# New order on the five engines in the second layer: weight map beside the row transform, statistics inside the column transform, mean additions between the square copies

### Which function is being tuned?

```python
x = x + _L0_conv_ref(_gn(x), ...)
x = x + _L1_conv_ref(_gn(x), ...)

def _L1_conv_ref(x, w1, b1, gn_gamma, gn_beta, w_dw, b_dw, w_pw, b_pw, w_fp, b_fp):
    gx = x.reshape(bg, cg, h, w)
    x_h = gx.mean(axis=3, keepdims=True); x_w = gx.mean(axis=2, keepdims=True)
    hw = einsum('oc,bcln->boln', w1, concat([x_h, x_w^T])) + b1
    gated = gx * sigmoid(hw[:, :, :h]) * sigmoid(hw[:, :, h:]^T)
    mu, var = gated.mean(axis=(-2, -1)), gated.var(axis=(-2, -1))
    x1 = (gated - mu) / sqrt(var + EPS) * gn_gamma + gn_beta
    dw = depthwise 3x3 conv(gx, w_dw) + b_dw
    x2 = einsum('oc,bchw->bohw', w_pw, dw) + b_pw
    fm = abs(rfft2(gx, norm='ortho')).mean(axis=-1)
    fmap = _bilinear_resize(fm, h, w)
    freq_feat = fmap * w_fp.sum(axis=1) + b_fp
    s1 = softmax(x1.mean(axis=(-2, -1))); s2 = softmax(x2.mean(axis=(-2, -1)))
    wts = einsum('bc,bchw->bhw', s1, x2) + einsum('bc,bchw->bhw', s2, x1)
    return gx * sigmoid(wts[:, None] + freq_feat)
```

### What was edited?

All of it is order, with three exceptions that come with it: the constant of the weight map moves from PSUM bank 7 to bank 6, the map's way back into `ROWS` takes 4 DMAs for each part instead of 8, and `add_low` is split in two halves.

- PE: `weight_map` and `constant` run behind the row transform, ahead of the column transform; `stats` of the next tile behind the second quarter of the column transform; `gate` and three `turn_fill` ahead of `frequency_turn`, one more ahead of `frequency_map`.
- DVE: `weights` between the two halves of `add_low`; the constant and the weight map ahead of the squares; variance, normalisation and `gate_input` between the second and the third square; the frequency map ahead of `logits`.
- ACT: `gate_stats` and `gate_softmax` first; `front` ahead of the spectrum; the four mean additions of the tile before behind one square each; `gate` ahead of the roots; `frequencies` inside `turned`.
- POOL: the power of the gate ahead of the halves.
- SP: part 0 of the map goes out, then the four stores of the tile before, then part 0 comes back, then part 1 out and back.

```diff
@@ -321,7 +321,7 @@
         scalar_spectrum = steps("scalar_spectrum", [f"b{k}" for k in range(4)] + ["nyq"]
                                 + [f"d{k}" for k in range(4)] + ["root0", "root1", "gsum", "fm"])
         vector_spectrum = steps("vector_spectrum", ["nyq"] + [f"d{k}" for k in range(4)] + ["sum0", "sum1"])
-        tensor_back = steps("tensor_back", ["gsum", "wmap", "fmap"] + [f"arg{q}" for q in range(4)])
+        tensor_back = steps("tensor_back", ["wmap", "gsum", "fmap"] + [f"arg{q}" for q in range(4)])
         vector_back = steps("vector_back", ["wmap", "fmap", "mean"] + [f"mul{q}" for q in range(4)])
         scalar_back = steps("scalar_back", [f"sig{q}" for q in range(4)] + [f"mean{q}" for q in range(4)])
         map_stored = sem("map_parts_stored")
@@ -407,18 +407,17 @@
             def map_out(i, m):
 
                 sp.wait_ge(vector_back.sem, vector_back.at(i, ("wmap", "fmap")[m]))
+                sp.dma_start(map_turn[m].rearrange("h g p w -> (h g) (p w)"), MAP[:, m]).then_inc(map_stored, 16)
+
+            def map_in(i, m):
+
                 if m == 0:
                     sp.wait_ge(scalar_spectrum.sem, scalar_spectrum.at(i, "gsum"))
-                sp.dma_start(map_turn[m].rearrange("h g p w -> (h g) (p w)"), MAP[:, m]).then_inc(map_stored, 16)
-
-            def map_in(i, m):
-
                 sp.wait_ge(map_stored, 16 * (2 * i + 1 + m))
                 for j in range(4):
                     r = 32 * j + NG * (1 + m)
-                    for p in range(2):
-                        sp.dma_start(ROWS[r:r + NG, p, :].rearrange("g (h w) -> g h w", w=W),
-                                     map_turn[m, 8 * j:8 * j + 8, :, p].rearrange("h g w -> g h w")).then_inc(mapl, 16)
+                    sp.dma_start(ROWS[r:r + NG].rearrange("g p (h w) -> g p h w", w=W),
+                                 map_turn[m, 8 * j:8 * j + 8].rearrange("h g p w -> g p h w")).then_inc(mapl, 16)
 
             def store_quarter(i, q):
 
@@ -431,11 +430,13 @@
                 if load:
                     load_low(i + 2, u)
                     load_x(i + 2)
-                for m in range(2):
-                    map_out(i, m)
-                    map_in(i, m)
-                for q in range(4):
-                    store_quarter(i, q)
+                map_out(i, 0)
+                if begun(i - 1):
+                    for q in range(4):
+                        store_quarter(i - 1, q)
+                map_in(i, 0)
+                map_out(i, 1)
+                map_in(i, 1)
 
             for u in range(2):
                 load_low(u, u)
@@ -448,6 +449,8 @@
             period(NT - 2, 0, load=False)
             period(NT - 1, 1, load=False)
             for q in range(4):
+                store_quarter(NT - 1, q)
+            for q in range(4):
 
                 sp.wait_ge(stored[q], 16 * NT)
 
@@ -483,14 +486,14 @@
 
                 if begun(i - 1):
                     pool.wait_ge(vector_front.sem, vector_front.at(i - 1, "cat"))
+                if not first:
+                    pool.wait_ge(vector_gate.sem, vector_gate.at(i - 1, "gvar"))
+                    pool.tensor_tensor(SM[:, 6:7], SM[:, 4:5], POWER, op=ALU.pow).then_inc(pool_gate.done("rstd"), 1)
                 rows = X[u].rearrange("p (k h s w) -> p k h s w", k=2, s=2, w=64)
                 for s in range(2):
                     pool.wait_ge(vector_front.sem, vector_front.at(i, f"add{2 * s + 1}"))
                     pool.tensor_tensor(TR[:, 1024 * s:1024 * s + 1024].rearrange("p (h w) -> p h w", w=64), rows[:, 0, :, s],
                                        rows[:, 1, :, s], op=ALU.add).then_inc(pool_front.done(f"half{s}"), 1)
-                if not first:
-                    pool.wait_ge(vector_gate.sem, vector_gate.at(i - 1, "gvar"))
-                    pool.tensor_tensor(SM[:, 6:7], SM[:, 4:5], POWER, op=ALU.pow).then_inc(pool_gate.done("rstd"), 1)
                 n = 1024
                 for k in range(5):
                     pool.wait_ge(pool_front.sem, pool_front.at(i, f"col{k - 1}" if k else "half1"))
@@ -601,7 +604,7 @@
                                accum_out=SM[:, 11:12]).then_inc(scalar_gate.done("exprow"), 1)
                 act.activation(SM[:, 12:13], SM[:, 9:10], ACT.Exp, bias=SM[:, 10:11]).then_inc(scalar_gate.done("expcol"), 1)
 
-            def turned(i):
+            def turned(i, before=None):
                 for k, (c0, n) in enumerate(TURN_FILLS):
 
                     act.wait_ge(tensor_turn.sem, tensor_turn.at(i, f"a{k}"))
@@ -615,6 +618,8 @@
                     act.activation(XT[:, :, c0:c0 + n, :].rearrange("p q (a h) e -> p a h q e", h=m),
                                    src[:, :, :, 0:P].rearrange("p a h (q e) -> p a h q e", e=2),
                                    ACT.Copy).then_inc(scalar_turn.done(f"a{k}"), 1)
+                    if k == 2 and before is not None:
+                        frequencies(before)
                 edge = bank[2][:, TURN + P:2 * TURN].rearrange("p (t g) -> p t g", g=NG)
                 act.activation(TP[0:64, :, 33, :], edge[64:128, :], ACT.Copy).then_inc(scalar_turn.done("pad0"), 1)
                 act.activation(TP[64:128, :, 33, :], edge[0:64, :], ACT.Copy).then_inc(scalar_turn.done("pad1"), 1)
@@ -646,11 +651,10 @@
                         act.wait_ge(vector_spectrum.sem, vector_spectrum.at(i - 1, f"d{k + 2}"))
                     act.activation(SQ[k % 2].rearrange("p j r n k -> p (j r n k)"), pair[k % 2][:, :],
                                    ACT.Square).then_inc(scalar_spectrum.done(f"d{k}"), 1)
-                    if k == 1:
-                        if begun(i - 1):
-                            add_mean(i - 1, 1 - u, 0)
-                        if new:
-                            front(i + 1, 1 - u)
+                    if begun(i - 1):
+                        add_mean(i - 1, 1 - u, k)
+                if new:
+                    gate(i + 1, 1 - u)
                 root(i, 0)
                 root(i, 1)
 
@@ -684,21 +688,18 @@
                                scale=0.5).then_inc(scalar_back.done(f"mean{q}"), 1)
 
             def period(i, u, new=True):
-                rows_done(i, 0)
-                rows_done(i, 1)
                 gate_stats(i)
-                rows_done(i, 2)
                 gate_softmax(i)
-                rows_done(i, 3)
+                for k in range(4):
+                    rows_done(i, k)
+                if new:
+                    front(i + 1, 1 - u)
                 spectrum(i, u, new)
                 group_sums(i)
-                if begun(i - 1):
-                    for q in range(1, 4):
-                        add_mean(i - 1, 1 - u, q)
-                frequencies(i)
                 if new:
-                    gate(i + 1, 1 - u)
-                    turned(i + 1)
+                    turned(i + 1, i)
+                else:
+                    frequencies(i)
                 back(i)
 
             front(0, 0)
@@ -963,11 +964,12 @@
                 top = 63 - 16 * q
                 return rows[:, top::-1, 1, :] if top == 15 else rows[:, top:top - 16:-1, 1, :]
 
-            def add_low(i, u):
-                dve.wait_ge(x_landed, 16 * (i + 1))
-                if begun(i - 2):
-                    dve.wait_ge(vector_back.sem, vector_back.at(i - 2, "mul3"))
-                for q in range(4):
+            def add_low(i, u, qs=range(4)):
+                if 0 in qs:
+                    dve.wait_ge(x_landed, 16 * (i + 1))
+                    if begun(i - 2):
+                        dve.wait_ge(vector_back.sem, vector_back.at(i - 2, "mul3"))
+                for q in qs:
 
                     dve.wait_ge(tensor_front.sem, tensor_front.at(i, f"up{q}"))
                     s = slice(q * 1024, q * 1024 + 1024)
@@ -1097,7 +1099,7 @@
 
             def constant(i):
                 dve.wait_ge(tensor_gate.sem, tensor_gate.at(i, "const"))
-                dve.tensor_tensor(SM[:, 19:20], bank[7][:, 66:67], wts0[:, :], op=ALU.add).then_inc(vector_gate.done("kcon"), 1)
+                dve.tensor_tensor(SM[:, 19:20], bank[6][:, 128:129], wts0[:, :], op=ALU.add).then_inc(vector_gate.done("kcon"), 1)
 
             def nyquist(i):
 
@@ -1146,29 +1148,31 @@
             def period(i, u, new=True):
 
                 if new:
-                    add_low(i + 1, 1 - u)
+                    add_low(i + 1, 1 - u, range(2))
                 weights(i)
                 if new:
+                    add_low(i + 1, 1 - u, range(2, 4))
                     sums(i + 1, 1 - u)
+                constant(i)
+                weight_map(i)
                 nyquist(i)
-                for k in range(4):
-                    squares(i, k)
-                constant(i)
+                squares(i, 0)
+                squares(i, 1)
                 if new:
                     variance(i + 1, 1 - u)
                     normalise(i + 1, 1 - u)
+                    gate_input(i + 1, 1 - u)
+                squares(i, 2)
```

(36 more changed lines are left out.)

### What does the profiler show before the change?

The page is one execution under the profiler, slowest core; times in us unless marked ns, Lnnn a source line. Parts: engine busy times, 40 slices in busy tenths (PEclk is TensorE's granted clock), DMA queues, the critical chain, the costliest instruction groups (busy, mean ns, idle before and its releaser), DMA issues.

```text
span 10029.0 us, 134895 instructions
## 1 busy us (share of the span) xinstructions
PE 7337.9 (73%) x43910; PEld 5872.6 (59%) x43910; DVE 6407.0 (64%) x8715; ACT 5365.1 (53%) x6631; POOL 1457.8 (15%) x1194
## 2 busy tenths in 40 slices
PE   5777777767777777777777777777777777777776
PEld 3555544446666666666666666666666666666665
DVE  6656666476666666666666666666666666666665
ACT  4333333025655555556555655555555656565555
POOL 0000000031111111111111111111111111111111
PEclk7666666688788887788888888888788888878887
DMA  6333433142222222222222222222222222222221
GB/s 247 147 134 134 157 145 134 32 119 78 78 83 82 84 78 78 78 78 78 78 78 80 78 81 83 85 80 78 78 78 78 78 78 80 78 78 84 83 82 67
DMA packets 561527, 928.81 MB, mean 93 GB/s; under 512 B 427504, under 2 KB 461264, under 8 KB 528720
## 3 DMA queue, kind: packets, MB, share of 16 engines
q1 hardware_dynamic: 561376, 928.26, 26.2%
q0 software_dynamic: 112, 0.05, 0.0%
HBM read 614.67 MB, written 313.52 MB: 93 GB/s over the span
## 4 chain that ended last, share of the span: by engine, by line
issue 59%; DVE 19%; PE 12%; POOL 4%; ACT 4%; DVEq 0%; DMA 0%; SPq 0%; ACTq 0%; POOLq 0%
DVE arena L979 5%; POOL arena L489 3%; DVE arena L1118 3%; DVE arena L762 3%; PE pair L1220 3%; PE pair L1262 2%; DVE arena L1090 2%; PE pair L1266 2%; ACT arena L631 1%; PE pair L1252 1%; PE pair L1241 1%; ACT arena L647 1%; PE pair L1225 1%; DVE arena L805 1%; ACT L631 1%
## 5 line engine op out<-in xcount | busy, mean ns | idle before, releaser
L1485 PE MATMUL pair<-arena,argw 32*128 32x512 f32 x2048 | 697.3, 1116 | 1154.0 <-DMA arena<-map_turn 1154.0
L1142 DVE SCALAR_TENSOR_TENSOR arena<-arena 128x1024 f32<-128x1024 f32 x512 | 623.7, 1280 | 1370.4 <-ACT arena L677 1370.4
L489 POOL TENSOR_TENSOR arena<-arena 128x1024 f32<-128x1024 f32 x256 | 603.1, 2356 | 5240.9 <-DVE arena L974 5240.9
L1404 PEld LDWEIGHTS pair<-dft_row,arena 128*128 128x128 f32 x8192 | 1158.8, 226 | 197.5 <-ACT arena L677 186.7
L1404 PE MATMUL pair<-dft_row,arena 128*128 128x128 f32 x8192 | 1241.5, 315 | 1.6 <-ACT arena L620 1.5
L677 ACT ACTIVATE arena<-pair,half 128x1024 f32<-128x1024 f32 x512 | 542.4, 1112 | 1282.0 <-PE pair L1485 1282.0
L1378 PE MATMUL pair<-turn,arena 128*128 128x164 f32 x8192 | 1227.0, 306 | 0.0
L1378 PEld LDWEIGHTS pair<-turn,arena 128*128 128x128 f32 x8192 | 1151.8, 190 | 0.0
L1434 PE MATMUL pair<-arena,dft_col 64*128 64x256 f32 (+1 forms) x8192 | 1118.1, 439 | 0.0
L1485 PEld LDWEIGHTS pair<-arena,argw 32*128 32x128 f32 x2048 | 228.0, 313 | 1453.6 <-DMA arena<-map_turn 1185.7
L1434 PEld LDWEIGHTS pair<-arena,dft_col 64*128 64x128 f32 x8192 | 941.3, 224 | 130.6
(11 more groups left out here) (215 smaller groups left out, 11826.1 us busy)
## 6 DMA issues: line engine op xcount, KB each, us to landing
arena<-in_x SPq DMA_DIRECT2D x256, 2048.0 KB, 7.7
out<-arena SPq DMA_DIRECT2D x512, 512.0 KB, 2.9
arena<-low SPq DMA_DIRECT2D x768, 68.0 KB, 2.5
arena<-map_turn SPq DMA_DIRECT2D x2048, 8.0 KB
low<-arena SPq DMA_DIRECT2D x96, 256.0 KB, 2.8
map_turn<-arena SPq DMA_DIRECT2D x256, 64.0 KB, 1.6
arena<-in_w_qkv_t SPq DMA_DIRECT2D x1, 3072.0 KB, 12.2
low<-arena SPq DMA_DIRECT2D x96, 32.0 KB, 2.7
```

The lines of the kernel that those rows point to most:

```text
L489: pool.tensor_tensor(TR[:, 1024 * s:1024 * s + 1024].rearrange("p (h w) -> p h w", w=64), rows[:, 0, :, s], rows[:, 1, :, s], op=ALU.add). ...
L1142: dve.scalar_tensor_tensor(SIG[r].rearrange("p (h w) -> p h w", w=64), SIG[r].rearrange("p (h w) -> p h w", w=64), PAR[u][:, 9:10], natura ...
L1404: ins = mm(bank[2 + 2 * (k % 2) + c // 4][:, (c % 4) * P:(c % 4 + 1) * P], data, dft_row[:, :], start=True, stop=True)
L1485: ins = mm(bank[2 * ARG_PAIRS[q] + e][:, :], argw[s, :], ROWS[s, q // 2, :], start=True, stop=True)
```

### What were the times without the change?

| what | value |
|---|---|
| time, median of 3 runs | 10031.42 us (10011.86 to 10037.48) |
| profiled execution, own time | 10030.84 us |
| its span | 10029.0 us |
| PE / PEld busy | 7337.9 (73%) / 5872.6 (59%) |
| DVE busy | 6407.0 (64%) |
| ACT busy | 5365.1 (53%) |
| POOL busy | 1457.8 (15%) |
| granted TensorE clock, mean | 0.774 |
| one period of the second stage (line 1090 starts at 5999.36 and again at 6060.82) | 61.46 us |
| in that period: PE / DVE / ACT busy | 45.67 / 39.79 / 36.57 us |

### What happened to the run time?

Change in run time: -9.4%.

The kernel after takes 9082.9 us (median of 4 runs, 9067.82 to 9105.35) against 10021.64 us before (10011.15 to 10037.48): a ratio of 0.9064, 95% interval 0.9037 to 0.9091, or 939 us less. The profiled execution has a span of 9066.0 us and a mean granted clock of 0.808.

What follows compares the result with a forecast made beforehand. A chain of waits, no engine, bounds each 61.46 us period; about 6 us of tail and 3.99 us idle, less delays, net 7 us, times 128 is 896 us, so about 9140 us, range 8850 to 9450 us.

Steps and rivals of the forecast that it cites:

- About 6 us from the tail: End of each period: part 0 moves beside the column transform, leaving only part 1's round trip; about 6 us less.
- The idle 3.99 us ahead of the statistics also goes: On PE, the 3.99 us it stands each period for the weight map's constant was to go.
- the weight map may run at the higher clock: Weight map on PE, 6.21 us at clock 0.57 before: at the higher clock, up to 3 us more a period saved.
- The frequency map comes little earlier: Counted against the gain: weight map delays the column transform, upsamplings are held back, roots wait behind mean additions and gate.
- A net 7 us a period: Gains less costs in each of 128 second-stage periods: 7 us, 896 us in all, so about 9140 us.
- The weights between the halves of the low-resolution additions: On DVE, `weights` between the halves of `add_low` was to hold back the last upsamplings; no separate size given.
- The roots behind four mean additions and the gate, the strongest way to slower: Roots bring the frequency map 8 us later than counted: 62.5 us a period, 10165 us; chance of slower overall 0.04.
- Four issues instead of eight: Part 1's way back on the tail, 5.7 us with its way out, was to lose some; no separate size given.

### Why was the prediction right?

The prediction was 9140 us with a range of 8850 to 9450 us; the kernel took 9082.9 us against 10021.64 us before. The main cause is the one it named: the small maps' way through DRAM at the end of each of 128 periods. In one period read from each trace, the way from the frequency map's copy to the arguments took 12.54 us before and 6.63 us after, because the weight map's part is made, stored and fetched ahead of the frequency map. With the queue alone set back so that both parts follow the frequency map, the kernel took 9581.15 us, 4.0 us more a period: this alone gives back 498 of the 939 us.

- **About 6 us from the tail.** Right in size: 5.91 us in that period. It has two causes that the prediction did not keep apart: a second round trip, and the 2 MB tile load that stood in front of the 64 KB map. With only that load moved behind the maps, the kernel before took 9692.96 us instead of 10012.24 us; the map's way out fell from 4.17 us to 1.57 us. The change takes this load away from the tail as well.
- **The idle 3.99 us ahead of the statistics also goes, and the weight map may run at the higher clock.** Both came: no wait there, and 3.57 us instead of 6.21 us for the weight map, at a granted clock of 1.00 (2.4 GHz) instead of 0.57.
- **The frequency map comes little earlier, held by the weight map, the upsamplings and the roots.** Right in size, 2.23 us earlier in the period, but the prediction missed what held it before. PE is done with the map 3.59 us later in the period than before (41.28 us behind the start of the row transform, where it was 37.69 us). In the kernel before DVE copied it 5.86 us after PE was done, as it stood behind the gate's columns; now DVE copies it at once.
- **A net 7 us a period.** Right: 7.37 us as a mean over the run, 6.85 us in the period read. That the sum fits this well is partly luck. The weight map's higher clock, for which the prediction set up to 3 us on top, came as well, with 2.64 us less in this period, and the two costs below that it did not have, the table load (1.29 us) and the four issues (1.21 us a period), took about as much.
- **The weights between the halves of the low-resolution additions counted as a cost.** The cost came, but the move gains more than it costs. PE stands 2.20 us for the fourth upsampling, behind a 128x1 multiply of the weights that took 2.23 us on DVE beside an addition on POOL; with the weights one quarter of the additions earlier the multiply took 0.16 us and the kernel 8710.18 us, 373 us less. With the weights and POOL's power put back, the kernel took 9578.74 us, 496 us more: PE stood 5.86 us a period for the constant of the weight map. With only the weight map and the queue's order moved in the kernel before, the time did not change beyond noise (10016.1 us against 10012.24 us), since most of the tail's gain went into the same wait for the constant. So the tail pays only together with other moves, and the weights are worth about half of the gain.
- **The roots behind four mean additions and the gate, the strongest way to slower.** It did not come about: the roots start 1.9 us later in the period (30.76 us behind the row transform's start, 28.86 us before), not 8 us, and these moves are part of the gain. With the mean additions put back the kernel took 9589.9 us, as they then hold the turned copies by 3.2 us; with the statistics put back, 9469.96 us, as PE and ACT then wait 4.8 us for the normalised tile.
- **Four issues instead of eight counted as a gain.** Wrong: with eight put back the kernel took 8916.1 us, 167 us less. Four issues take 2.59 us and eight 2.69 us, but the arguments start 2.17 us behind the last of four and 1.44 us behind the last of eight.
- **A term left out.** The gate's Tanh moved ahead of the roots, so the table for the last Tanh is loaded for 1.28 us behind the arguments, on the chain; the piece from the arguments to the next row transform grew by 1.29 us. The Trainium skill, "ScalarE: Activation LUTs", section What ACT_TABLE_LOAD costs, gives about 1283 ns for the load and about 1380 ns for a drain. The trace agrees on the load; it shows no drain behind it, as the Tanh starts 0.02 us behind the load's end. With the table loaded early by an added 128x1 Tanh the kernel took 8747.06 us, 336 us less.

The gains of the parts do not add up. Putting back the weight map's place, the weights, the mean additions or the statistics, each alone, costs 685, 496, 507 and 387 us, 2075 us in sum, where the whole change is worth 939 us. So they overlap: any one of them left late gives a good part of the gain back, and the numbers don't say which share of the 939 us is whose.

### What carries over to other kernels?

When a transfer is taken off the end of a loop, follow the operands of what is moved earlier: the weight map alone gained nothing, as its constant's operand was still late, and half of the whole gain went when the weights alone were put back. Look at what stands in front of a small transfer in its queue, and at whether a table load moves onto the chain when a function of the same table moves away; the two were worth 319 us and 336 us by one or two lines each. A version that beats both kernels came from what the trace after showed: weights behind the first quarter of the additions, the table loaded early and eight transfers a part took 8296.6 us.

### What did the runs show of the hardware that was not expected?

- A multiply of 128x1 on VectorE took 2.23 us beside a 2.35 us addition on GpSimd that had started 0.14 us before it, and 0.16 us with GpSimd idle.
- The same 64 KB came back sooner behind the last issue in eight DMAs of 8 KB (1.44 us) than in four of 16 KB (2.17 us), at nearly the same issue time.
- The granted clock of the arguments differed behind the same idle time: 0.50 behind 4.17 us in the kernel after, 0.94 over the first 1.2 us behind 4.18 us with the table loaded early. The last work of PE ahead of the idle time was the same turn fill of 0.80 us, but the 6.6 us ahead of the frequency map's copy had run at 0.74 and at 1.00. What decides it was not tried.
- ACT's load of the Tanh table ran behind the wait for the arguments, not ahead of it. An added 128x1 Tanh of 0.29 us ahead of the wait took it off the chain.
